# One more step between the parts of a block's work in the merged scatter and sum loop

### What is the reference?

```python
edge_index = jnp.stack([src, dst])           # 103125 edges, of 3125 nodes
h = relu(layernorm(x))
B = jnp.exp(-edge_weight)
x = x + segment_sum(B[:, None] * h[dst], src)          # layer 0
# layer 2 sums the raw attributes of the edges by source
aggr_msg = segment_sum(edge_attr_64, src)
# layer 3 has a message of each edge, whose part of the edge alone is
edge_attr_64 @ W1a[64:]
```

### What was edited?

In each engine's list of stages an empty stage is put in, so that the copying of the turned block stands behind the slot's second step (it was the first), the projection behind the third (second), and the reading behind the fourth (third). The turning stays ahead of the first step, and nothing else moves. The blocks that run without steps do the same as before.

```diff
-                in_stream(act, [prepare, empty_turned], beside, nothing, step,
+                in_stream(act, [prepare, nothing, empty_turned], beside, nothing, step,
...
-                in_stream(dve, [nothing, prepare, rank_next, project], beside, open_batch, step,
+                in_stream(dve, [nothing, prepare, rank_next, nothing, project], beside, open_batch, step,
...
-                in_stream(pe, [prepare, nothing, project], beside, nothing, step, lambda: use_matrix(NG - 1, NT - 1))
+                in_stream(pe, [prepare, nothing, nothing, project], beside, nothing, step, lambda: use_matrix(NG - 1, NT - 1))
```

### What did one profiled run look like?

One profiled execution on the slowest core, in us unless ns is written; L12 is line 12 of the kernel. 1 busy time (PEld: TensorE's weight loads), 2 busy tenths in 40 slices (PEclk: granted clock), 3 DMA queues, 4 the chain that ended last, 5 costly groups with the idle time before them and its releaser, 6 DMA issues. The chain is left out here.

```text
span 2089.4 us, 56604 instructions
## 1 busy us (share of the span) xinstructions
PE 1708.0 (82%) x17883; PEld 1413.4 (68%) x17883; DVE 1178.1 (56%) x3508; ACT 1061.1 (51%) x2694; POOL 1109.9 (53%) x1006
## 2 busy tenths in 40 slices
PE   3773788887888887888787878898888689999987
PEld 0663676776767676767676767777677577777774
DVE  7544455445545455545454545555444778988871
ACT  0111555555655565556565655587411256666652
POOL 0677787777777777777777777720000022222220
PEclk8555889889999899989998999999887599999996
DMA  8227444444544454445444544443371199999980
GB/s 93 54 49 153 125 132 128 129 125 119 136 130 119 117 139 131 123 122 137 122 126 120 137 126 129 129 117 99 141 277 49 35 280 294 304 309 302 294 269 17
DMA packets 317717, 309.99 MB, mean 148 GB/s; under 512 B 114160, under 2 KB 271469, under 8 KB 315836
## 3 DMA queue, kind: packets, MB, share of 16 engines
q1 hardware_dynamic: 219803, 170.35, 30.6%
q0 software_dynamic: 73200, 69.98, 13.7%
q10 hardware_dynamic: 24497, 66.84, 9.0%
HBM read 226.26 MB, written 79.84 MB: 147 GB/s over the span
## 5 line engine op out<-in xcount | busy, mean ns | idle before, releaser
L675 POOL DMA_INDIRECT sorted_rows<-rowbuf,posbuf x825 | 1013.9, 1229 | 360.9 <-issue 301.6
L737 ACT ACTIVATE weighted<-one_hots,window 128x125 f32<-128x125 bf16 x1300 | 421.0, 399 | 409.5 <-DVE one_hots L1126 408.9
L1005 PE MATMUL ps_mat<-by_src,weighted 128*125 128x125 f32 x2600 | 401.0, 302 | 196.5 <-ACT by_src L739 195.9
L1005 PEld LDWEIGHTS ps_mat<-by_src,weighted 128*125 128x125 f32 x2600 | 349.2, 209 | 241.2 <-ACT by_src L739 227.6
L1676 POOL DMA_DIRECT2D window<-sorted_rows x150 | 82.8, 552 | 423.5 <-issue 236.5
L899 DVE TENSOR_SCALAR_CACHE_REDUCE counts<-ps_mat 128x250 bf16<-128x250 f32 x325 | 136.2, 419 | 283.2 <-ACT mat L722 282.9
L1650 ACT ACTIVATE by_src<-src_hot 128x500 f32<-128x500 bf16 x325 | 216.7, 674 | 141.0 <-PE ps_msg_t L1626 98.4
L789 DVE TENSOR_SCALAR rowbuf<-ps_x 125x384 f32<-125x384 f32 (+1 forms) x150 | 78.0, 520 | 327.9 <-PE ps_x L956 327.9
L1126 DVE TENSOR_TENSOR one_hots<-iota,keys_of_windows 128x1000 bf16<-128x1000 f16 x325 | 220.5, 678 | 32.1 <-issue 25.3
L993 PE MATMUL ps_sums<-by_src,window 128*64 128x125 f32 x2600 | 219.0, 294 | 0.0
L1626 PE MATMUL ps_msg_t<-by_src,msg 128*64 128x125 f32 x2600 | 210.6, 283 | 0.0
(11 more groups left out here) (259 smaller groups left out, 2076.1 us busy)
## 6 DMA issues: line engine op xcount, KB each, us to landing
window<-sorted_rows SPq DMA_DIRECT2D x650, 99.0 KB
window<-sorted_rows SPq DMA_DIRECT2D x500, 97.5 KB, 4.4
key_row<-key_rows ACTq DMA_DIRECT2D x77, 384.0 KB, 5.6
ea<-in_edge_attr_dram SPq DMA_DIRECT2D x75, 308.0 KB
count_ring<-counts SPq DMA_DIRECT2D x12, 1600.0 KB, 9.3
counts<-counts ACTq DMA_DIRECT2D x39, 384.0 KB
window<-sorted_rows POOLq DMA_DIRECT2D x150, 97.5 KB, 4.5
key_row<-key_rows ACTq DMA_DIRECT2D x26, 512.0 KB, 6.1
```

Of the source, the lines that this page charges most:

```text
L675: nc.gpsimd.indirect_dma_start(g["rows"], bass.IndirectOffsetOnAxis(ap=posbuf[j][:, t:t + 1], axis=0), rowbuf[j][:, t, :], None).then_inc( ...
L737: nc.scalar.activation(weighted[:, q % RING, t, :], hot[:, q % RING, OF_DST, 0:NP, t], ACT.Copy, scale=window[:, f % 2, i, t // 2, t % 2, ...
L1005: nc.tensor.matmul(ps_mat[slot3(q)][0:NP, 0, w * NP:(w + 1) * NP], weighted[:, q % RING, 2 * w + j, :], by_src[:, q % RING, 2 * w + j, :], ...
```

### What were the times without the change?

| what | value |
|---|---|
| median of 3 runs | 2092.47 us (2080.3 to 2102.55) |
| the profiled execution | 2091.05 us |
| its span | 2089.4 us |
| mean granted TensorE clock | 0.872 |
| TensorE busy | 1708.0 us, 82% |
| VectorE busy | 1178.1 us, 56% |
| ScalarE busy | 1061.1 us, 51% |
| GpSimd busy | 1109.9 us, 53%, of it 1013.9 us in the 825 scatters |

### Faster or slower?

Run time went down by 0.75%.

| | median | runs |
|---|---|---|
| before | 2085.78 us (2072.03 to 2102.55) | 20 |
| after | 2070.42 us (2060.35 to 2083.49) | 20 |

The ratio is 0.9925, with a 95% interval of 0.99 to 0.9949: the change takes off 15.4 us, 0.75%.

What follows compares the result with a forecast made beforehand. Two chains, GpSimd and a ring of the other three engines, were taken as almost level. The ring's some 70 us saving was limited by GpSimd to 35 us, giving 2058 us, range 2032 to 2095 in 8 cases of 10.

Steps and rivals of the forecast that it cites:

- What bounds the stage: In the looped stage GpSimd's scatters (16.7 us a block) run almost level with a ring of VectorE, TensorE and ScalarE.
- The worth to the ring: Over 66 slots, 66 x 1.4 less 11 x 2: some 70 us saved if nothing else binds.
- 0.9 us a slot for the projection and reading: TensorE has a prepared step after the projection, and the next block's turning falls into the gap: about 0.9 us saved.
- 0.5 us for ScalarE's stand in front of the turned block: ScalarE no longer waits 1.3 us a block for the turned block; TensorE felt some 0.5 us of that.
- 2 us lost at each end of the loop: VectorE's loop end falls behind the late reading, ahead of wanted one-hots: perhaps 2 us lost a round.
- The 4 us for the loop's end: The loop's end costs VectorE about 4 us once in six slots (19.7 us in 6 waits).
- Three quarters of GpSimd's 46 us of removable waits for positions: GpSimd binds in the whole stage: 56.6 us less 0.3 us for each of 35 waits; three quarters taken, 35 us.
- the main case: GpSimd's binding limits the saving to 35 us, giving 2058 us; chance 0.66 for faster by over 1%.
- The threat: Positions come a step later, loop's end and turning hang on the late reading: 0.5 us a slot longer, 2125 us.
- the case that had been given 0.22: The kernel's time after the change stays within 1% of before, chance 0.22.

Runs made afterwards that it cites:

- the repeated pair: The whole change and the move of ScalarE's copy alone, each run again against the kernel before (2086.35 us): 2074.64 us and 2066.21 us.
- ScalarE's part alone: Only ScalarE's copy of the turned block moved behind the second step, against the kernel before: ratio 0.9817 (2058.65 us), repeated 0.989 (2066.21 us).

### Why was the prediction right in direction and too large in size?

**The cause.** The loop does six blocks in a round, one in each of its six slots. VectorE, ScalarE and TensorE wait for each other in a ring, and GpSimd scatters the blocks that they have made ready. Before the change the ring set the round, at 105.4 us, while GpSimd's scatters need 101.0 us. The reordering sped up the ring by more than that difference, so GpSimd's pace caught it. The number that shows it: with one of the 11 scatters of each block left out, the old order still took 105.5 us a round and the new one fell to 98.6 us, and the kernels differed by 74.1 us; with all 11 scatters the rounds are 105.4 and 102.8 us and the medians differ by 15.4 us.

**What bounds the stage: right.** The prediction said that two chains run almost level, and that GpSimd would bind next. Leaving out a scatter did nothing for the old order's round and took 4.2 us from the new one's.

**The worth to the ring, 70 us if nothing else binds: right in the sum.** It measured 74.1 us with one scatter of each block left out in both orders. The split into 0.9 us a slot for the projection and reading, 0.5 us for ScalarE's stand in front of the turned block, and 2 us lost at each end of the loop was not measured term by term, so that the sum came out may be in part luck. Moving ScalarE's copy alone brought the round to 101.6 us, a gain of 3.8 us where 0.5 us a slot gives 3.0 us; as GpSimd's 101.0 us cap it, that term was too small. Moving projection and reading alone brought 102.7 us, 2.7 us less, where 0.9 us a slot and the loss of 2 us give 3.4 us; how much of this shortfall is the cap can't be told. The 4 us for the loop's end were the longest of six waits; their mean is 3.3 us.

**Three quarters of GpSimd's 46 us of removable waits for positions, 35 us: this step failed in size.** The change brought in 15.4 us by the medians. GpSimd's waits for positions, less 0.3 us each for its own pace, fell from 46.1 to 28.7 - 15 x 0.3 = 24.2 us, so 22 us were removed, not 35. One part was never there to win: 8.4 us of the 56.6 us lie ahead of 170 us, in the first blocks, which run without steps and which the change doesn't touch; with the change they are 8.1 us. From there on the waits fell from 48.1 to 20.6 us. Most of these 20.6 us come with the later projection and reading: with ScalarE's copy moved alone, and these two left in place, 6.4 us are left there (in the repeated pair 9.3 us against 19.0 us). Over the whole stage that removes 35.7 us (33.4 us in the repeat), the three quarters that had been forecast, and the last matrix of the loop ended 35.3 us earlier than before (1459.6 against 1494.8 us), where the whole change has 21.9 us (1473.0 us). The way the charge comes about is read from one chain of the trace. Each pair's windows are now asked for before their rows have landed, and VectorE's waits for them grew from 28.8 to 122.0 us (37.1 us with ScalarE's copy moved alone). The positions come 28.7 us after such a load has begun, GpSimd has 27.3 us of work, and it stood still for 2.6 us; in six other rounds it stood for 1.1 to 4.2 us and in the rest not at all. The prediction took the reading's delay into account only as a threat to the other side, and not as a charge on the main case.

**The threat, that the later reading makes each slot longer by 0.5 us and the kernel slower: did not come.** In each traced kernel with the new order or a part of it the mean round is shorter than the old 105.4 us.

**The chances.** The forecast was 2058 us, with 0.66 for faster by over 1%. The time, 2070.42 us, lies within the range of 2032 to 2095 us, but the gain of 0.75% falls into the case that had been given 0.22. The forecast took off its 35 us from a median of three runs, 2092.47 us, which 20 runs put at 2085.78 us; from that value the same step would have given some 2051 us, further off.

**What stays open.** ScalarE's part alone measured 0.9817 and then 0.989 of before, the whole change 0.9925 and 0.9932. The traces put its last scatter 7 to 16 us earlier than the whole change's. That its loop is the faster one is what both pairs of traces show; that it is the faster kernel is not shown, as its two traces lose 14 to 16 us again in the last stretch of the program at a lower TensorE clock (see below). With the old order in the slot that opens a pair of windows alone, GpSimd's waits moved by one and three blocks and their sum hardly fell (25.7 against 26.9 us), so by which link the later projection and reading cost GpSimd the rest is not settled.

### What carries over to other kernels?

When a reordering removes stalls, first work out the floor of the engine that is next, here 66 scatters of 1.53 us in a round of 105.4 us; it caps the gain, and two parts that each reach it do not add. Then ask what each moved piece is an input of: putting the copy later only took away a stall, while putting projection and reading later as well delayed the capping engine's own input, and in the two pairs of traces the loop then ended 13.4 and 4.7 us later. Try such parts one by one before taking them together.

### What did the runs show of the hardware?

Most indirect DMAs of one column keep GpSimd for 1.19 us (median of 825), and the next starts 0.30 us later. This is so too from 712.16 to 722.60 us, while windows are loaded. Its pace is 1.49 us a column at best and 1.53 us on average. The Trainium skill, "Perfetto Trace Analysis", on the DMA instruction SWDGE, says that such a span ends with the last descriptor made and not with the data moved; in line with it, at 1003.84 us GpSimd had stood 1.25 us for rows of the block before, at the kernel's own wait behind the fourth column of the next block. The other seven such waits in this trace are 0.30 us each, no more than its own pace.

ScalarE's part alone did not pass all of its loop's gain on. The work behind the loop is the same in every kernel (some 7676 matmuls), yet it ran longer there. Here are the busy times from the last matrix of the loop to the end (stretch, us, PE, PEld, DVE, ACT, POOL, granted clock, DMA share, GB/s), of the whole change:

```profile
1470.80:2064.40 593.60, 526.16 (x7676) 416.44 (x7674) 408.52 (x1221) 262.52 (x427) 93.81 (x176) 0.89 0.70 223
```

and of ScalarE's part alone:

```profile
1457.40:2064.50 607.10, 538.05 (x7676) 422.42 (x7674) 409.75 (x1221) 262.15 (x427) 94.46 (x176) 0.87 0.69 218
```

The second loop ended 13.4 us earlier, and the rest took 13.5 us longer, at a mean granted clock of 0.87 against 0.89. The repeated pair shows the same: 605.9 us at 0.87 against 595.4 us at 0.89. It isn't that a faster loop makes the rest slower: with ten columns the new order ended its loop 70.6 us earlier than the old one, and the rest took 592.4 us against 595.8 us.

The traces show where the time goes. From the last window load of GpSimd to the end, the whole change takes 65.9 us and ScalarE's part alone 81.8 us (79.8 us in its repeat); the six other traces take 65.5 to 67.7 us. In all of them TensorE first stands nearly still, 1.1 us busy in ten in the whole change and 1.5 us in ScalarE's part, and the granted clock falls to 0.50, which is 1.2 GHz. In the whole change it is back at 0.98 (2.4 GHz is 1.00) in the ten us from 2048.5 us. In ScalarE's part alone it stays at 0.50 from 2002.7 us to the end, and in its repeat from 2006.4 us. Why the clock came back in seven traces and not in these two was not tried. A gain in one stage can so be lost in a later one, and the loop's own times have to be read beside the kernel's.

The spread of one kernel's runs largely follows the clock as well: the 20 runs of the whole change go from 2060.35 us at 0.882 to 2083.49 us at 0.872.
